# The last mixture of experts in one block: first gathers in the sort, rings of four, the bias in the row copies

## The chip, the core and the metric

The kernel runs on one core of a Trainium2 chip. The metric is the device time of one execution in microseconds (us). Engines: TensorE (PE; PEld is its weight load), VectorE (DVE), ScalarE (ACT), GpSimd (POOL), and SyncE (SP), which here only issues DMAs.

## The reference

Eight layers work on x, 8 batches of 256 tokens with 256 features: four times an attention over a context, then a feed-forward layer, each on a layer norm of x and added to it. The change is in the last layer, a mixture of experts (8 experts, two chosen by each token):

```python
gate_probs = softmax(x @ gate_w + gate_b)
weights, selected = top_k(gate_probs, 2);  weights = weights / sum(weights)
comb = zeros((n, 8)).at[arange(n)[:, None], selected].set(weights)
h = gelu(einsum('nd,edf->enf', x, w1) + b1)      # 256 -> 1024
expert_out = einsum('enf,efd->end', h, w2) + b2  # 1024 -> 256
out = einsum('ne,end->nd', comb, expert_out)
x = x + out
```

## The kernel before

`program` runs the layers one after another. All of x lies in SBUF as `c.X`: 16 tiles of 128 tokens. In the two mixtures (`moe_gated_ffn`, tiles named f1; `moe_gelu_ffn`, f3) the 4096 pairs of token and expert are sorted by expert into NG = 39 tiles of 128 rows, each of one expert. The profile leaves numbers out of names: f_rows_in is f1's or f3's `XG`, by its line.

`moe_gelu_ffn` has four stages, each a block (a block ends when all engines have arrived there; without `no_gpsimd_drain=True` GpSimd is drained first).

1. `transpose_x` normalises x, stores its rows to DRAM (`XN`) and computes the routing logits.
2. `dispatch` sorts. `Router.pick` finds both choices of each token; products on TensorE and steps on VectorE give each pair its place; TensorE's 32 products at L2612 list the tiles' rows (semaphore `listed`). VectorE makes from them `token_at` (which row of XN each row of a tile is) and `result_at` (where its result goes). Before it does, `Router.weigh` makes the choices' weights. With `transposed`, TensorE (`turn_pe`) and ScalarE (`turn_act`) then turn the weights into `combT`, for the bias. Meanwhile SP loads `W2` (`load`, 8 DMAs of 1 MB). The first mixture shares this function and passes `first_rows`, with which GpSimd gathers the first four tiles inside the sort.
3. The mixture's block runs `piped_tiles`: for each tile `g`, GpSimd gathers 128 rows from DRAM into `XG` (`move_rows`, ring of 2), TensorE turns them (`turn`), multiplies them by the expert's first matrix (`up`), and, after ScalarE's gelu, by the second (`down`); VectorE copies the expert's first matrix to a fixed place (`copy_w`) and the result out of PSUM (`copy_y`); GpSimd scatters it to DRAM (`YS`), 4 tiles behind the gathers. Each tile takes 16 products in `up`, 2 in `turn` and 8 in `down`, each of two passes in f32. TensorE's loop body holds 2 tiles; in the first mixture's loop, ring of 4, it holds 4.
4. `combine`, a block of its own: SP reads the results back (8 DMAs of 512 KB), TensorE makes the bias of every token from `combT`, and VectorE adds, for two tiles of tokens at a time, the bias (L2782) and 2 x 2 weighted rows (L2789); SP stores the output of each such pair.

## Time and profile before

| | us |
|---|---|
| median of 3 runs | 1805.18 (1804.78 to 1806.4) |
| the profiled execution | 1805.82 |
| its span, first to last instruction | 1804.0 |
| TensorE busy | 1616.8 (90%) |
| VectorE busy | 959.3 (53%) |
| ScalarE busy | 562.8 (31%) |
| GpSimd busy | 613.1 (34%) |

All starts below are in us from the span's start. Busy shares are over the whole span, in which the stages have different limits; so what a stage waits for is read from its own stretch.

### The profile page before, as it was taken

What the parts mean: (1) busy time and instruction counts of PE and PEld (TensorE: products, weight loads), DVE (VectorE), ACT (ScalarE), POOL (GpSimd) and SP (SyncE); (2) the same over time, 40 slices, a digit from 0 to 9 for tenths busy, and PEclk for the clock granted to TensorE, in tenths of its full rate; (3) what the DMA queues carried; (4) which work ended last, traced back from release to release, by engine and by line L of the source; (5) the groups of instructions that cost most, each with busy time, mean ns of one, the idle gap of its engine ahead of it and who ended that gap; (6) DMA issues with size and microseconds to landing.
All of it is one profiled execution on the core that took longest, in us unless ns stands there. A gap on an engine that the chain in (4) does not pass through costs nothing. (4 is left out here: it accounts for less than half of the span.)

```text
span 1804.0 us, 27260 instructions
## 1 busy us (share of the span) xinstructions
PE 1616.8 (90%) x9970; PEld 1198.3 (66%) x9971; DVE 959.3 (53%) x1685; ACT 562.8 (31%) x1156; POOL 613.1 (34%) x464
## 2 busy tenths in 40 slices
PE   8899779798999999889997979999989739999995
PEld 4466567667878888657755644555547529999993
DVE  2599778845666666462358933233359762222224
ACT  3332244331111111323324544222125413333330
POOL 0045523304444444126732402333314212333330
PEclk9999979999999999999998999999999969999996
DMA  6200000040000000132330020000030141111114
GB/s 205 67 18 27 9 1 0 19 169 1 1 1 1 1 1 1 65 121 93 102 124 1 1 108 1 1 1 1 1 158 31 47 198 32 35 38 35 38 29 149
DMA packets 35816, 87.10 MB, mean 48 GB/s; under 512 B 5008, under 2 KB 22032, under 8 KB 33168
## 3 DMA queue, kind: packets, MB, share of 16 engines
q1 hardware_dynamic: 28240, 65.43, 10.3%
q0 software_dynamic: 7488, 20.46, 3.6%
q8 instruction: 60, 0.98, 0.2%
q14 instruction: 28, 0.23, 0.0%
HBM read 69.35 MB, written 16.52 MB: 48 GB/s over the span
## 5 line engine op out<-in xcount | busy, mean ns | idle before, releaser
L703 PE MATMUL a_staging<-a_xT,a_M 128*128 128x256 f32 x768 | 172.9, 386 | 8.2 <-DVE a_V L847 7.5
L703 PEld LDWEIGHTS a_staging<-a_xT,a_M 128*128 128x128 f32 x768 | 143.5, 193 | 36.4 <-DVE a_V L847 10.3
L896 POOL TENSOR_TENSOR a_rotated<-a_U,a_V 128x512 f32<-128x512 f32 x96 | 122.6, 1278 | 118.9 <-DVE a_V L847 118.9
L2876 PEld LDWEIGHTS f_up<-f_rows_t,f_w_static 128*128 128x128 f32 x1248 | 146.7, 193 | 1.9
L2876 PE MATMUL f_up<-f_rows_t,f_w_static 128*128 128x128 f32 x1248 | 146.8, 276 | 0.0
L2920 ACT ACTIVATE f_hidden<-f_up,f_w_static 128x128 f32<-128x128 f32 x312 | 89.2, 369 | 176.6 <-PE f_up L2876 176.6
L2887 PE MATMUL f_down<-f_w,f_hidden 128*128 x624 | 141.0, 379 | 0.0
L2887 PEld LDWEIGHTS f_down<-f_w,f_hidden 128*128 128x128 f32 x624 | 115.6, 190 | 14.2
L2948 DVE COPY f_rows_out<-f_down 128x256 f32<-128x256 f32 x39 | 16.6, 425 | 191.2 <-PE f_down L2887 191.2
L2716 POOL DMA_INDIRECT f_results<-f_rows_out,f_result_at x39 | 64.0, 1642 | 125.6 <-DVE f_rows_out L2948 125.6
L2422 DVE TENSOR_TENSOR f_eg<-f_gate_p,f_base_gate 128x512 f32<-128x512 f32 (+1 forms) x48 | 31.0, 646 | 139.9 <-PE f_up_p L2179 120.2
L1220 POOL TENSOR_TENSOR a_S<-a_S,a_rc 128x1024 f32<-128x1024 f32 x32 | 60.2, 1903 | 129.0 <-DVE a_rc L1176 129.0
L844 DVE TENSOR_TENSOR a_U<-a_staging,a_trig 128x512 f32<-128x512 f32 x96 | 66.2, 689 | 56.4 <-PE a_staging L703 56.4
L2487 POOL TENSOR_TENSOR f_eh<-f_es,f_eu 128x512 f32<-128x512 f32 (+1 forms) x48 | 56.5, 1177 | 61.5 <-ACT f_es L2398 53.3
L2471 POOL TENSOR_TENSOR f_base_h<-f_base_s,f_base_up 128x512 f32<-128x512 f32 (+1 forms) x24 | 28.4, 1184 | 142.0 <-ACT f_base_up L2352 90.7
L806 ACT ACTIVATE a_PT<-a_turned 128x512 f32<-128x512 f32 x32 | 17.3, 596 | 176.3 <-PE a_turned L752 176.3
L1514 POOL TENSOR_TENSOR f_squares<-f_hidden 128x512 f32<-128x512 f32 x32 | 42.9, 1342 | 84.5 <-DVE f_hidden L1473 84.5
L899 POOL TENSOR_TENSOR a_S<-a_S,a_rc 128x1024 f32<-128x1024 f32 x16 | 30.1, 1902 | 121.2 <-DVE a_rc L864 121.2
L475 POOL TENSOR_TENSOR a_S<-a_S,a_rc 128x1024 f32<-128x1024 f32 x16 | 32.3, 2042 | 110.8 <-DVE a_rc L438 110.8
L2942 DVE COPY f_w_static<-f_w 128x2056 f32 x39 | 48.2, 1238 | 37.6 <-issue 27.3
L2707 POOL DMA_INDIRECT f_rows_in<-f_rows,f_token_at x39 | 39.0, 1001 | 75.8 <-PE f_rows_p L2867 33.8
L338 PE MATMUL a_scores<-a_keys,a_xT 128*128 128x512 f32 x128 | 58.2, 608 | 1.4 <-ACT a_xT L385 1.4
(379 smaller groups left out, 3585.0 us busy)
## 6 DMA issues: line engine op xcount, KB each, us to landing
f_w<-in_f_w SPq DMA_DIRECT2D x8, 1028.0 KB, 12.0
f_rows_back<-f_results SPq DMA_DIRECT2D x16, 512.0 KB, 8.5
f_w<-in_f_w SPq DMA_DIRECT2D x8, 1024.0 KB, 11.8
a_raw<-in_a_raw SPq DMA_DIRECT2D x8, 768.0 KB, 4.5
a_raw<-in_a_raw SPq DMA_DIRECT2D x8, 576.0 KB, 4.8
f_rows<-f_xn SPq DMA_DIRECT2D x8, 512.0 KB, 3.0
f_raw<-in_f_w SPq DMA_DIRECT2D x8, 384.0 KB, 3.1
f_w_expert<-in_f_we SPq DMA_DIRECT2D x1, 2816.0 KB, 10.9
```

Source lines behind the costliest of these rows:

```text
L338: ins = nc.tensor.matmul(self.SC[:, t, half * 512:(half + 1) * 512], xT[:, k, t * P:(t + 1) * P], self.KP[:, k, b, half * 512:(half + 1) * ...
L703: ins = nc.tensor.matmul(self.STG[:, i % 2, ab * SQ:(ab + 1) * SQ], self.M[:, k, ab, ch * P:(ch + 1) * P], xT[:, b % 2, k, :], start=(k == ...
L844: nc.vector.tensor_tensor(U[:, u], q, tr[:, 0:2, :], ALU.mult).then_inc(r_products, 1)
L896: nc.gpsimd.tensor_tensor(QR[:, ch], U[:, u], V[:, u], ALU.add).then_inc(r_done, 1)
L1220: self.nc.gpsimd.tensor_tensor(S3, S3, self.rc[:, p, t, :, None].to_broadcast([P, H, L]), ALU.mult).then_inc(self.divided, 1)
L1514: nc.gpsimd.tensor_tensor(SQH[:, p, :], HS[:, p, :], HS[:, p, :], ALU.mult).then_inc(sq_done, 1)
L2487: nc.gpsimd.tensor_tensor(self.HE[:, e, 0:w], self.SG[:, e, 0:w], self.UU[:, e, 0:w], ALU.mult).then_inc(self.eh_done, 1)
L2716: nc.gpsimd.indirect_dma_start(YS, bass.IndirectOffsetOnAxis(ap=result_at[:, t:t + 1], axis=0), YB[:, t % 2, :], None).then_inc(y_stored[t ...
L2876: ins = nc.tensor.matmul(PH[:, p, ch * P:(ch + 1) * P], WS[:, p, k * GELU_F + ch * P:k * GELU_F + (ch + 1) * P], XGT[:, p, k * P:(k + 1) * ...
L2887: ins = nc.tensor.matmul(PY[:, p, 0:D], HS[:, p, ch * P:(ch + 1) * P], w2.rearrange("p a d -> p (a d)"), start=(ch == 0), stop=(ch == n_ch ...
L2920: nc.scalar.activation(HS[:, p, ch * P:(ch + 1) * P], PH[:, p, ch * P:(ch + 1) * P], ACT.Gelu_apprx_tanh, bias=b1).then_inc(h_done, 1)
L2942: nc.vector.tensor_copy(WS[:, p, :], W1[:, ds(e, 1), :].rearrange("p a d -> p (a d)")).then_inc(w_copied, 1)
```

## The change

- `dispatch`, for both mixtures: `router.weigh` and the reductions to `weight` stand behind `token_at` and `result_at`.
- In f3 the bias of the experts is loaded on all partitions (`B2`, 1 MB, a ninth DMA behind W2) and added where a tile's result leaves PSUM (`add_bias`). `combT`, `turn_pe`, `turn_act` and the bias products are gone.
- f3's first four gathers are issued in the sort (`first_rows`). `XG` and `YB` become rings of four, scatters run 6 tiles behind the gathers, the loop bodies of all engines hold 4 tiles.
- The sum stands in the mixture's block, on SP and VectorE, behind a semaphore `results_stored`. The rows come back into memory of W2, in 16 DMAs of 256 KB.
- Semaphores: those of the third attention and f2 are retired and cleared by GpSimd at the start of the fourth attention.

```diff
-    def __init__(self, c, ctx, name, PL, renorm, bias=None, transposed=False, into=None):
+    def __init__(self, c, ctx, name, PL, renorm, bias=None, into=None):
...
-                if router.transposed:
-                    router.turn_act(act)
...
-                router.weigh(dve)
-                for ch in range(CHOICES):
-                    v.tensor_reduce(weight[:, ch * NT:(ch + 1) * NT], comb[:, :, (2 + ch) * E:(3 + ch) * E],
-                                    AX.X, ALU.add)
...
                 link(v.tensor_tensor(result_at[:], ef[:], free[:], ALU.add))
+                router.weigh(dve)
+                for ch in range(CHOICES):
+                    v.tensor_reduce(weight[:, ch * NT:(ch + 1) * NT], comb[:, :, (2 + ch) * E:(3 + ch) * E],
+                                    AX.X, ALU.add)
...
-        combT = sb("comb_t", [4 * E, NT * P])
-        comb = sb("comb4", [P, NT, 4 * E])
+        XG, B2 = sb("rows_in", [P, RING, D]), sb("bias_down", [P, E, D])
+        gathered, y_stored = c.f3_gathered, c.f3_stored
+
+        def gather(token_at, g):
+            nc.gpsimd.indirect_dma_start(XG[:, g % RING, :], None, XN, bass.IndirectOffsetOnAxis(
+                ap=token_at[:, g:g + 1], axis=0)).then_inc(gathered[g % RING], 16)
+
+        def first_rows(token_at):
+            for g in range(RING):
+                gather(token_at, g)
+
         with nc.psum_tensor("f3_logits", [P, TPB, NBLK, EW], F32) as PL:
...
+                sp.dma_start(B2[:], d["f3_b2"]).then_inc(w_loaded, 16)
+
+            router = lambda tmp: Router(c, tmp, "f3", by_tokens(PL), renorm=True, bias=small[:, KC * EW:KC * EW + E])
+            token_at, result_at, _, expert_of, weight = dispatch(c, ctx, "f3", router, loads=load, first_rows=first_rows)
         with ExitStack() as m:
             mb = lambda n, s: m.enter_context(nc.sbuf_tensor(f"f3_{n}", s, F32))
             ps = lambda n, s: m.enter_context(nc.psum_tensor(f"f3_{n}", s, F32))
-            XG, XGT, WS = mb("rows_in", [P, 2, D]), mb("rows_t", [P, 2, D]), mb("w_static", [P, 2, GELU_STATIC])
-            HS, YB = mb("hidden", [P, 2, n_ch * P]), mb("rows_out", [P, 2, D])
+            XGT, WS = mb("rows_t", [P, 2, D]), mb("w_static", [P, 2, GELU_STATIC])
+            HS, YB = mb("hidden", [P, 2, n_ch * P]), mb("rows_out", [P, RING, D])
+            YG = W2[:, :, 0:CHOICES * 2 * D].rearrange("p b (c t d) -> p b c t d", c=CHOICES, t=2)
             PX, PH, PY = ps("rows_p", [P, 2, 512]), ps("up", [P, 2, n_ch * P]), ps("down", [P, 2, 512])
-            gathered, y_stored = [sem("gathered0"), sem("gathered1")], [sem("y_stored0"), sem("y_stored1")]
-            y_free = sem("y_free")
+            y_free, results_stored = sem("y_free"), sem("results_stored")
+            back, used, stored = [sem(f"back{b}") for b in range(NB)], sem("back_used"), sem("out_stored")
...
-            with nc.Block() as block:
+            with nc.Block(no_gpsimd_drain=True) as block:
                 @block.gpsimd
                 def _(pool):
-
-                    credit(pool, x_read, 2)
-                    credit(pool, y_free, 2)
-                    move_rows(nc, pool, 4, XN, XG, gathered, x_read, token_at, YB, YS, y_stored, y_free, y_copied,
-                              result_at)
+                    credit(pool, y_free, RING)
+                    lag = RING + 2
+                    landed = lambda t: pool.wait_ge(y_stored[t % RING], 16 * (t // RING + 1))
+                    for g in range(RING, NG + lag):
+                        if g < NG:
+                            pool.wait_ge(x_read, g - RING + 1)
+                            gather(token_at, g)
+                        t = g - lag
+                        if t >= 0:
+                            if t >= 2:
+                                landed(t - 2)
+                                pool.sem_inc(y_free, 1)
+                            pool.wait_ge(y_copied, 2 + t + 1)
+                            nc.gpsimd.indirect_dma_start(YS, bass.IndirectOffsetOnAxis(ap=result_at[:, t:t + 1], axis=0),
+                                                         YB[:, t % RING, :], None).then_inc(y_stored[t % RING], 16)
+                    landed(NG - 2)
+                    landed(NG - 1)
+                    pool.sem_inc(results_stored, 1)
+
+                @block.sync
+                def _(sp):
+                    sp.wait_ge(results_stored, 1)
+                    for b in range(NB):
+                        for ch in range(CHOICES):
+                            r = (ch * NT + 2 * b) * P
+                            sp.dma_start(YG[:, b, ch], YS[r:r + 2 * P].rearrange("(t p) d -> p t d", p=P)
+                                         ).then_inc(back[b], 16)
+                    for b in range(NB):
+                        sp.wait_ge(used, 2 * CHOICES * (b + 1))
+                        sp.dma_start(out[b].rearrange("(t p) d -> p t d", p=P), c.X[:, 2 * b:2 * b + 2, :]
+                                     ).then_inc(stored, 16)
+                    sp.wait_ge(stored, 16 * NB)
 
                 @block.tensor
                 def _(pe):
-                    pe.wait_ge(w_loaded, 2 * 16 * E)
+                    pe.wait_ge(w_loaded, all_loaded)
...
-                    def turn(g, i, p):
-                        pe.wait_ge(gathered[p], 16 * i + 16)
+                    def turn(g, i, q):
+                        p = q % 2
+                        pe.wait_ge(gathered[q], 16 * i + 16)
                         for k in range(KC):
-                            ins = nc.tensor.transpose(PX[:, p, k * P:(k + 1) * P], XG[:, p, k * P:(k + 1) * P],
+                            ins = nc.tensor.transpose(PX[:, p, k * P:(k + 1) * P], XG[:, q, k * P:(k + 1) * P],
                                                       c.ident[:])
...
+                    piped_tiles(pe, first, step, 2, RING)
...
-                    def copy_y(g, i, p):
+                    def add_bias(g, q):
+                        e = which(dve, g)
                         dve.wait_ge(y_free, g + 1)
                         dve.wait_ge(down_done, g + 1)
-                        nc.vector.tensor_copy(YB[:, p, :], PY[:, p, 0:D]).then_inc(y_copied, 1)
+                        nc.vector.tensor_tensor(YB[:, q, :], PY[:, q % 2, 0:D],
+                                                B2[:, ds(e, 1), :].rearrange("p a d -> p (a d)"), ALU.add
+                                                ).then_inc(y_copied, 1)
 
...
+                    piped_tiles(dve, first, step, 2, RING)
+
+                    for b in range(NB):
+                        dve.wait_ge(back[b], 16 * CHOICES)
+                        for ch in range(CHOICES):
+                            for i in range(2):
+                                t = 2 * b + i
+                                if ch:
+                                    dve.wait_ge(used, 4 * b + 1 + i)
+                                nc.vector.scalar_tensor_tensor(
+                                    c.X[:, t, :], YG[:, b, ch, i, :], weight[:, ch * NT + t:ch * NT + t + 1],
+                                    c.X[:, t, :], ALU.mult, ALU.add).then_inc(used, 1)
 
...
-        combine(c, "f3", YS, weight, bias=(combT, small[0:4 * E, KC * EW + E:]), out=out)
...
             lora_ffn(c, d)
+            retire(c)
...
-    b2 = np.concatenate([np.zeros((2 * E, D), np.float32), g("L3_ffn_b2"), g("L3_ffn_b2")])
-    d["f3_small"] = rows(by_k(padded(g("L3_ffn_gate_w"))), np.broadcast_to(g("L3_ffn_gate_b"), (P, E)), b2)
+    d["f3_b2"] = np.broadcast_to(g("L3_ffn_b2").reshape(-1), (P, E * D)).reshape(P, E, D)
+    d["f3_small"] = rows(by_k(padded(g("L3_ffn_gate_w"))), np.broadcast_to(g("L3_ffn_gate_b"), (P, E)))
```

The order of VectorE's instructions at the end of f3's sort before the change. `f_sorting` is the PSUM tile that TensorE's list lies in, `f_weight` the choices' weights:

```order
L1717 TENSOR_TENSOR f_probs<-f_probs,f_route_inv 128x128
L1719 TENSOR_TENSOR f_comb<-f_first_at,f_probs 128x16x8
L1719 TENSOR_TENSOR f_comb<-f_second_at,f_probs 128x16x8
L2685 TENSOR_REDUCE f_weight<-f_comb 128x16 x2
L2688 COPY f_expert_f<-f_sorting 128x39
L2689 SCALAR_TENSOR_TENSOR f_expert_f<-f_sorting,f_expert_f 128x39
L2690 TENSOR_SCALAR f_second<-f_sorting 128x39
L2691 SCALAR_TENSOR_TENSOR f_token_at<-f_second,f_expert_f 128x39
```

And with the change, from there to the end of the sort:

```order
L2646 SCALAR_TENSOR_TENSOR f_token_at<-f_second,f_expert_f 128x39
L2648 TENSOR_SCALAR f_free<-f_sorting 128x39
L2649 TENSOR_TENSOR f_free<-f_free,sort_const 128x39
L2650 TENSOR_TENSOR f_result_at<-f_expert_f,f_free 128x39
L1710 TENSOR_TENSOR f_rest<-f_first_at,f_second_at 128x128
L1711 TENSOR_TENSOR f_rest<-f_rest,f_probs 128x128
L1712 TENSOR_REDUCE f_route_max<-f_rest 128x16
L1713 RECIPROCAL f_route_inv<-f_route_max 128x16
L1714 TENSOR_TENSOR f_probs<-f_probs,f_route_inv 128x128
L1716 TENSOR_TENSOR f_comb<-f_first_at,f_probs 128x16x8
L1716 TENSOR_TENSOR f_comb<-f_second_at,f_probs 128x16x8
L2653 TENSOR_REDUCE f_weight<-f_comb 128x16 x2
```

The weights moved from ahead of the token list to the end. GpSimd's rows at the same place, before (a branch stands where a block ends or begins):

```order
L2573 TENSOR_TENSOR f_id_parts<-f_id_parts,sort_const 128x16x39 x2
L2561 UNCONDITIONAL_BRANCH
L2851 UNCONDITIONAL_BRANCH
L2707 DMA f_rows_in<-f_rows,f_token_at 128x256 x5
L2716 DMA f_results<-f_rows_out,f_result_at 9088x256
```

And with the change:

```order
L2536 TENSOR_TENSOR f_id_parts<-f_id_parts,sort_const 128x16x39 x2
L2709 DMA f_rows_in<-f_rows,f_token_at 128x256 x4
L2524 UNCONDITIONAL_BRANCH
L2743 UNCONDITIONAL_BRANCH
L2709 DMA f_rows_in<-f_rows,f_token_at 128x256 x3
L2758 DMA f_results<-f_rows_out,f_result_at 9088x256
```

Four gathers moved ahead of the block's end, and the first scatter follows the seventh gather, not the fifth. VectorE's rows from the last tile to the sum, before (f_bias is the bias of two tiles of tokens in PSUM):

```order
L2948 COPY f_rows_out<-f_down 128x256 x3
L2850 UNCONDITIONAL_BRANCH
L2776 UNCONDITIONAL_BRANCH
L2782 TENSOR_TENSOR X<-X,f_bias 128x512
L2789 SCALAR_TENSOR_TENSOR X<-f_rows_back,f_weight,X 128x256 x4
L2782 TENSOR_TENSOR X<-X,f_bias 128x512
```

And with the change (f_w is W2, which now holds the rows read back):

```order
L2740 TENSOR_LOAD f_expert_of
L2740 ISA x2
L2868 ISA
L2868 TENSOR_TENSOR f_rows_out<-f_down,f_bias_down 128x256
L2891 SCALAR_TENSOR_TENSOR X<-f_w,f_weight,X 128x256 x32
L2742 UNCONDITIONAL_BRANCH
```

The block's end between tiles and sum is gone, as are the eight additions of the bias; each tile's copy became an addition with a register load ahead of it.

## Rows read from the trace of the kernel before

**Rows 1.** Busy time by stretch (windows): engines, granted clock, DMA share, GB/s.
```profile
...
1445.00:1470.00 25.00, 4.54 (x34) 3.41 (x33) 21.25 (x54) 2.96 (x3) 2.43 (x2) 0.59 0.82 336
1484.00:1767.70 283.70, 283.68 (x1948) 267.22 (x1946) 61.94 (x75) 101.04 (x351) 98.01 (x74) 0.99 0.11 35
1767.70:1777.70 10.00, 0.00 (x0) 0.00 (x0) 0.42 (x1) 0.00 (x0) 0.97 (x1) 0.62 0.04 13
1777.70:1804.00 26.30, 14.63 (x32) 10.12 (x32) 18.24 (x40) 0.00 (x0) 0.00 (x0) 0.50 0.73 239
...
```

**Rows 2.** Timeline, end of the sort to the first product of the mixture.
```profile
...
1469.69 0.96 PE L2612 MATMUL f_sorting<-f_id_parts,f_at_lane 128*128 128x117 bf16 x8 [0.17 <-DVE f_at_lane L2675]
...
1470.71 0.29 DVE L1713 TENSOR_TENSOR f_rest<-f_first_at,f_second_at 128x128 f32<-128x128 f32 x1
...
1473.22 0.19 DVE L2688 COPY f_expert_f<-f_sorting 128x39 f32<-128x39 f32 x1
...
1473.91 0.20 DVE L2691 SCALAR_TENSOR_TENSOR f_token_at<-f_second,f_expert_f 128x39 uint32<-128x39 f32 x1
...
1476.55 0.59 ACT L1742 ACTIVATE f_comb_t<-f_pcomb 32x512 f32<-32x512 f32 x1 [0.27 <-PE f_pcomb L1735]
1478.30 1.59 POOL L2707 DMA_INDIRECT f_rows_in<-f_rows,f_token_at  x1 [13.38 <-SPq L2850]
1478.54 2.38 DVE L2942 COPY f_w_static<-f_w 128x2056 f32 x2 [3.85 <-issue]
...
1481.67 0.69 PE L2867 MATMUL f_rows_p<-ident,f_rows_in 128*128 128x128 f32 x2 [5.16 <-DMA f_rows_in<-f_rows,f_token_at]
...
1483.87 8.65 PEld L2876 LDWEIGHTS f_up<-f_rows_t,f_w_static 128*128 128x128 f32 x64
...
```

**Rows 3.** The sort block's end (line view), last mixture.
```profile
...
L2561 DVEq EVENT_SEMAPHORE  x2: 21/21/21, 1475.0 to 1477.4; - x2
...
```

**Rows 4.** The same line for the first mixture's sort.
```profile
...
L2561 POOLq EVENT_SEMAPHORE  x2: 17/17/17, 812.6 to 812.7; - x2
...
```

**Rows 5.** Timeline of the first mixture around that block end.
```profile
...
809.54 1.14 POOL L1889 DMA_INDIRECT f_rows_in<-f_rows,f_token_at  x1 [0.16 <-issue]
...
813.15 0.41 PE L1972 MATMUL f_rows_p<-ident,f_rows_in 128*128 128x128 f32 x2 [1.73 <-PEq L2561]
813.50 0.94 POOL L1889 DMA_INDIRECT f_rows_in<-f_rows,f_token_at  x1 [0.30 <-issue]
...
```

**Rows 6.** Timeline of one tile in the steady loop.
```profile
...
1503.73 0.42 DVE L2948 COPY f_rows_out<-f_down 128x256 f32<-128x256 f32 x1 [5.06 <-PE f_down L2887]
...
1504.99 1.48 DVE L2942 COPY f_w_static<-f_w 128x2056 f32 x1 [0.83 <-issue]
...
1510.71 3.73 PE L2876 MATMUL f_up<-f_rows_t,f_w_static 128*128 128x128 f32 x32
...
```

**Rows 7.** A pass of the loop at L1411, same columns as rows 1.
```profile
...
270.90:297.60 26.70, 23.59 (x132) 19.88 (x133) 22.81 (x33) 11.89 (x19) 10.73 (x8) 1.00 0.00 0
...
```

**Rows 8.** Timeline, the last scatter.
```profile
...
1768.49 0.97 POOL L2716 DMA_INDIRECT f_results<-f_rows_out,f_result_at  x1 [2.48 <-DVE f_rows_out L2948]
```

**Rows 9.** The mixture block's end (line view): count, ns min/median/max, start.
```profile
...
L2850 POOLq DRAIN  x1: 6421/6421/6421, 1771.1 to 1771.1; - x1
...
```

**Rows 10.** Timeline of the sum.
```profile
...
1777.74 8.63 SPq L2755 DMA_DIRECT2D f_rows_back<-f_results  x8
...
1783.66 1.67 DVE L2789 SCALAR_TENSOR_TENSOR X<-f_rows_back,f_weight,X 128x256 f32<-128x256 f32 x4 [3.10 <-DMA f_rows_back<-f_results]
1785.25 0.68 DVE L2782 TENSOR_TENSOR X<-X,f_bias 128x512 f32<-128x512 f32 x1
...
```

**Rows 11.** Landing times of the eight loads back (L2755).
```profile
...
DMA to landing us min/median/max: 4.5/8.5/9.6
```

**Rows 12.** Landing times of the eight stores of the output (L2759).
```profile
...
DMA to landing us min/median/max: 2.1/3.0/6.6
```

**Rows 13.** Stretch in the sum with loads and stores in flight.
```profile
...
1786.00:1788.00 2.00, 2.00 (x6) 1.33 (x4) 2.00 (x5) 0.00 (x0) 0.00 (x0) 0.50 1.08 352
...
```

More of the change, by code:

```diff
@@ L1641 @@
 class Router:
-    def __init__(self, c, ctx, name, PL, renorm, bias=None, transposed=False, into=None):
+    def __init__(self, c, ctx, name, PL, renorm, bias=None, into=None):
         nc = c.nc
         sb = lambda n, s: ctx.enter_context(nc.sbuf_tensor(f"{name}_{n}", s, F32))
-        self.c, self.PL, self.renorm, self.bias, self.transposed = c, PL, renorm, bias, transposed
-        self.comb = into[0] if into else sb("comb", [P, NT, 4 * E])
-        self.combT = into[1] if into else sb("combT", [4 * E, NT * P]) if transposed else None
+        self.c, self.PL, self.renorm, self.bias = c, PL, renorm, bias
+        self.comb = into if into is not None else sb("comb", [P, NT, 4 * E])
         self.S3 = [P, NT, E]
@@ L2833, in load @@
                     sp.dma_start(W2[:, e, :], d["f3_w2"][e]).then_inc(w_loaded, 16)
-            router = lambda tmp: Router(c, tmp, "f3", by_tokens(PL), renorm=True, bias=small[:, KC * EW:KC * EW + E],
-                                        transposed=True, into=(comb, combT))
-            token_at, result_at, _, expert_of, weight = dispatch(c, ctx, "f3", router, loads=load)
+                sp.dma_start(B2[:], d["f3_b2"]).then_inc(w_loaded, 16)
+            router = lambda tmp: Router(c, tmp, "f3", by_tokens(PL), renorm=True, bias=small[:, KC * EW:KC * EW + E])
+            token_at, result_at, _, expert_of, weight = dispatch(c, ctx, "f3", router, loads=load, first_rows=first_rows)
         with ExitStack() as m:
@@ L2895, in first, with step @@
                         up(0, 0)
-                    def step(g, i, p):
+                    def step(g, i, q):
                         if exists(g + 1):
-                            up(g + 1, 1 - p)
+                            up(g + 1, (q + 1) % 2)
                         if exists(g + 2):
-                            turn(g + 2, i + 1, p)
-                        down(g, p)
-                    piped_tiles(pe, first, step, 2)
+                            turn(g + 2, i + (q + 2) // RING, (q + 2) % RING)
+                        down(g, q % 2)
+                    piped_tiles(pe, first, step, 2, RING)
                 @block.scalar
@@ L2908, in copy @@
                     def copy(g, p):
[L2909 removed]
+                        act.wait_ge(x_read, g + 1)
                         nc.scalar.activation(XGT[:, p, :], PX[:, p, 0:D], ACT.Copy).then_inc(xt_copied, 1)
@@ L2926, in first, with step @@
                         gelu(0, 0)
-                    def step(g, i, p):
+                    def step(g, i, q):
                         if exists(g + 1):
-                            gelu(g + 1, 1 - p)
+                            gelu(g + 1, (q + 1) % 2)
                         if exists(g + 2):
-                            copy(g + 2, p)
-                    piped_tiles(act, first, step, 2)
+                            copy(g + 2, q % 2)
+                    piped_tiles(act, first, step, 2, RING)
                 @block.vector
                 def _(dve):
-                    dve.wait_ge(w_loaded, 2 * 16 * E)
+                    dve.wait_ge(w_loaded, all_loaded)
                     def copy_w(g, p):
@@ L3040, in program @@
         c.f1_stored = [ctx.enter_context(nc.semaphore(f"f1_stored{p}")) for p in range(RING)]
+        c.f3_stored = [ctx.enter_context(nc.semaphore(f"f3_stored{p}")) for p in range(RING)]
+        c.f3_gathered = [ctx.enter_context(nc.semaphore(f"f3_gathered{p}")) for p in range(RING)]
         c.f1_gathered = [ctx.enter_context(nc.semaphore(f"f1_gathered{p}")) for p in range(RING)]
```

110 lines of the change are left out of this document (6 added, 104 removed).

## The prediction, written before the changed kernel ran

> **What bounds the kernel now.** I read the page first: TensorE is busy 90% of the span, which says nothing of one stage. So I cut the last layer into stretches [rows 1]. In the mixture's loop, 1484.0 to 1767.7, TensorE is busy 283.68 of 283.7 us: nothing but fewer or faster products shortens it. On both sides TensorE has nothing or little to do, and there time is spent in a chain of small steps. The reader should see three such places.
>
> First, the timeline from the sort's end to the first product [rows 2]. The list that TensorE makes ends at 1469.69 + 0.96 = 1470.65, but VectorE works on the weights from 1470.71 and reads the list only at 1473.22, 2.51 later; `token_at` is done at 1474.11. The block ends for all at 1477.4, after ScalarE's last copy for the bias (to 1477.14), though VectorE had arrived at 1475.0 [rows 2, 3]. The first gather starts at 1478.30, its rows are there at 1481.67 (3.37 later), and `up` starts at 1483.87, behind the second tile.
>
> Second, the loop's end. The last scatter starts at 1768.49 [rows 8]. GpSimd reaches the block's end at 1771.1, behind its wait for that scatter, so the scatter took 2.6; then GpSimd drains for 6.42 [rows 9], and SP's first load is issued at 1777.74 [rows 10].
>
> Third, the sum, from there to 1804.0: 26.3 us. Data is there for VectorE at 1783.66, 5.9 after the issue. Then a pair of token tiles takes 1.59 for the weighted rows (1785.25 - 1783.66), and 0.68 for the bias [rows 10].
>
> **The change, part by part.** *Token list ahead of the weights.* It moves `token_at` 2.5 earlier, to 1471.6, since TensorE's list is done at 1470.65. VectorE's work is the same, so it still arrives at 1475.0. In the first mixture the same edit is worth nothing: its first gather starts 0.16 behind GpSimd's own product, with no wait for VectorE [rows 5]; that product is the cover.
>
> *No turning of the weights.* ScalarE and TensorE have nothing behind the list. The block ends when VectorE arrives: 1475.0 + 0.2 = 1475.2, 2.2 earlier. The condition is that GpSimd, with four gathers, isn't later. In the first mixture GpSimd was through the block's end at 812.7 [rows 4], and its fourth gather started at 813.50 [rows 5]: its queue runs 0.8 ahead of the work. There four gathers started 1.32 apart. From 1471.6 + 0.3 = 1471.9 (0.3 is the pause that rows 5 show ahead of a gather) the fourth starts at 1475.9, 0.7 behind 1475.2: just hidden.
>
> *First product.* TensorE's first turn started 0.45 behind the block's end in the first mixture (813.15 - 812.7) [rows 4, 5], so at 1475.65; the rows are there at 1471.9 + 3.37 = 1475.3. The second tile's come 1.3 to 1.9 later (1.9 is the first gather's 1.59 [rows 2] and the pause 0.3), at 1476.6 to 1477.2. VectorE starts its first weight copy 1.14 behind the block's end (1478.54 - 1477.4), so at 1476.34, and needs 1.19 (half of 2.38) [rows 2, 3]: 1477.5. `up` starts at about 1477.7. Gain 1483.87 - 1477.7 = **6.2**. If the data were never late, VectorE's copy alone allows 6.4; if the block had to wait until all four gathers ran at 1.9 each, it would end at 1479.5 and `up` start at 1481.9: 2.0. The far end is less likely, as rows 4 and 5 show the queue ahead of the work.
>
> *B2's load* stands behind W2's. 336 GB/s over 25 us [rows 1] are the 8.4 MB of W2, so it has landed by 1470.0 at the latest; 1 MB more at that rate is 3.1, so 1473.1. The sort's 5 us after 1470 hide it; uncovered it would cost its 3.1.
>
> *The loop.* Same products, so 0. `add_bias` reads one operand from PSUM and one from SBUF. Not shown at 256 columns; it lies between the copy's 0.42 and the 0.68 of 512 columns [rows 6, 10]. Its register load comes ahead of the wait for `down`, in which VectorE sits idle for 5.06. The weight copy ends at 1506.47 and TensorE wants it at 1510.71 [rows 6]: 4.2 of cover. Uncovered, 0.3 on 39 tiles would be 12 us. Once, on the last tile, up to 0.26 lies on the path; I take 0.1. The rings of four and the two tiles more of lag only loosen waits that TensorE doesn't have.
>
> *No drain.* SP waits for `results_stored`, which GpSimd gives where it now starts to drain: 1771.1 instead of 1777.74. Gain 6.6, less the 0.1: **6.5**. A drain that waits for nothing else can't be refunded: the scatters are awaited before it.
>
> *The sum.* The first two loads are together 512 KB, which landed in 4.5 at best [rows 11], so VectorE starts 4.6 behind SP. Eight times 1.59 is 12.7, with the last instruction's tail 0.1: VectorE ends 17.4 behind SP (23.7 now). Now the DMA engines: 26.3 x 239 GB/s = 6.29 MB in and out [rows 1]; with both in flight they moved 352 GB/s [rows 13], so 17.9 us. Before and after it lie 5.9 less the 3.0 that the first 1.05 MB took: 2.9. So the last store can't have landed before 20.8 behind SP, while VectorE's end and the fastest store (2.1) [rows 12] and the last 0.3 of the block give 19.8. The later counts: 20.8. The bias additions are thus removed, 5.4 of VectorE's time, but the DMAs take over. Gain 26.3 - 20.8 = **5.5**. Bounds: 6.5 if the DMAs hide; 0 if they moved only the mean 239 GB/s, a rate that has VectorE's pace in it, so I stay near 352.
>
> *Clearing the retired semaphores* is one instruction of GpSimd at the start of the fourth attention, where it waits for VectorE. I put 0.
>
> **Sum.** 6.2 + 6.5 + 5.5 = 18.2. The profiled execution took 1805.82 (span 1804.0, 1.8 around it): 1787.6. The median of the runs is 0.64 below it, so I predict **1787.0**.
>
> **Rivals.** *A, the gathers hold the sort's block.* Against row 2's 1.59, the gathers of the first mixture took 0.94 to 1.14 when VectorE was idle [rows 5]. Here three run beside VectorE's weights. At a pitch of 1.9 the fourth starts at 1477.6, GpSimd arrives 0.8 before, at 1476.8, and 1.6 is lost: 1788.6; with the far bound above 1791.2. For it speaks the 1.59 beside the weight copy; against it, that those are 128x2056 copies and these are operations of 0.29.
> The Trainium skill ("SBUF — State Buffer", section "SBUF: two separate sides") says that GpSimd can't write descriptors while VectorE holds the ports that they share, which a large f32 copy does and, against a GpSimd operation that reads SBUF, one with two SBUF operands too. By it the weights' additions and products would hold the gathers up as well; the longer 1.59 agrees with it.
>
> *B, the sum is carried by the DMAs more than I reckon.* The stores queue behind 4.2 MB of loads in one queue. At 310 GB/s instead of 352 the 6.29 MB take 20.3: 2.4 more, 1789.4. For it: the slowest store took 6.6 [rows 12]. Against it: 352 is from just such a stretch.
>
> *C, slower: TensorE's loop body no longer stays loaded.* In the loop, 1948 products' passes and 1946 weight loads are 100 a tile [rows 1]; the body grows from 200 to 400 of them. If the nine passes each had to fetch again, and each fetch cost what a gather takes from start to data, 3.4 [rows 2], that is 31: 1817.6. It decides the sign from 18.2 / 9 = 2.0 a pass. Against it: another loop has 132 + 133 = 265 in a pass, and no DMA at all ran in it [rows 7]. Between 265 and 400 no row says anything.
> The Trainium skill ("Runtime: NRT & Kernel Launch", section "Instruction fetch mechanics") says that a taken branch to outside of the loaded pages stalls for a fetch, and that pages are of 256 instructions; it gives TensorE room for 2048, by which 400 stay loaded. Rows 7 agree as far as they go.
>
> *D, no change:* the gain is lost to both A's far bound and a sum at the stretch's mean rate, 2.0 + 6.5 + 0 = 8.5, and the rest to a longer tile: 0.25 us on 39 tiles, from a late weight copy. Within 0.2%, which is 3.6 us and about what a measurement of this kernel can tell from no change.
>
> **How the numbers follow.** Forecast 75% (own range 1785.0 to 1789.0), A 10%, B 8%, C 4%, D 3%. A and B lie on the slow side and up to 1791; below, VectorE's and the stores' limits leave at most 0.2 + 1.0 more, and the profiled one's distance from the median is 0.6. Range 1784.5 to 1791.0. Faster by over 0.2%: forecast, A and B, 93%; same 3%; slower 4%.
>
> **What would show it.** In the trace after: the first gather at about 1471.9; `up` at about 1477.7; a steady tile as long as before (283.7 over 39); SP's first load 2.6 behind the last scatter; VectorE's first weighted rows 4.6 behind that; 32 of them in 12.8; the end 20.8 behind SP, with stores landing later than 2.1 after issue. I am wrong if GpSimd reaches the sort's end after VectorE, if a tile gets longer, if GpSimd's queue still drains ahead of SP, or if the groups of rows wait for data.

## The result, and the profile after

| | before | after |
|---|---|---|
| median of 4 runs each, same chip | 1805.09 (1804.78 to 1806.4) | 1789.76 (1789.01 to 1791.03) |
| the profiled execution | 1805.82 | 1791.03 |
| its span | 1804.0 | 1787.4 |

The ratio is 0.9914, 95% interval 0.9897 to 0.9932: 15.3 us faster by the medians, 16.6 by the profiled spans. The sort's last product ends at 1468.6 to 1471.5 in the profiled executions below, whatever the edit behind it, so the head is read from the list's end on, and the sum from SP's first load on.

The stretches of after (windows: from the list to `up`, `up` of tiles 0 and 1, the loop, the sum; the number behind the five engines is the granted clock of TensorE, 0.50 for 1.2 GHz and 1.00 for 2.4 GHz), for [rows 1]:

```profile
...
1470.90:1477.90 7.00, 1.36 (x5) 0.58 (x4) 5.09 (x19) 1.23 (x3) 4.73 (x4) 0.50 0.20 56
1477.90:1488.00 10.10, 10.03 (x65) 10.06 (x66) 2.30 (x2) 4.25 (x13) 2.52 (x3) 0.70 0.14 41
1488.00:1763.20 275.20, 275.13 (x1884) 258.68 (x1882) 60.67 (x74) 95.91 (x337) 92.52 (x71) 1.00 0.11 34
...
1766.50:1787.40 20.90, 0.00 (x0) 0.00 (x0) 12.84 (x32) 0.00 (x0) 0.00 (x0) 0.52 0.92 301
...
```

TensorE is still never idle in the loop. The stretch between it and SP's first load has gone from 10.0 to 3.3, the sum from 26.3 to 20.9. The granted clock in the second row, 0.70, is the surprise. The timeline, for [rows 2]:

```profile
...
1470.01 0.97 PE L2573 MATMUL f_sorting<-f_id_parts,f_at_lane 128*128 128x117 bf16 x8 [0.17 <-DVE f_at_lane L2634]
...
1471.08 0.20 DVE L2643 COPY f_expert_f<-f_sorting 128x39 f32<-128x39 f32 x1
...
1472.26 1.01 POOL L2709 DMA_INDIRECT f_rows_in<-f_rows,f_token_at  x1 [7.01 <-DVE f_token_at L2646]
...
1476.09 1.85 POOL L2709 DMA_INDIRECT f_rows_in<-f_rows,f_token_at  x1 [0.30 <-issue]
...
1476.59 2.38 DVE L2861 COPY f_w_static<-f_w 128x2056 f32 x2 [1.41 <-issue]
...
1477.97 10.19 PE L2796 MATMUL f_up<-f_rows_t,f_w_static 128*128 128x128 f32 x64 [0.97 <-DVE f_w_static L2861]
...
1488.00 0.38 PE L2787 MATMUL f_rows_p<-ident,f_rows_in 128*128 128x128 f32 x2
...
```

The list ends at 1470.98 and VectorE reads it 0.10 later (2.57 before); the first gather starts at 1472.26 (predicted 1471.9), and TensorE's turn stands at 1475.71:

```profile
...
1475.71 0.66 PE L2787 MATMUL f_rows_p<-ident,f_rows_in 128*128 128x128 f32 x2 [4.73 <-PEq L2524]
...
```

The block's end in the line view (two mixtures in one row; the last start is the one to read), for [rows 3, 4]:

```profile
...
L2524 DVEq EVENT_SEMAPHORE  x4: 21/21/21, 804.7 to 1475.5; - x4
...
L2524 POOLq EVENT_SEMAPHORE  x4: 17/17/17, 813.1 to 1475.4; - x4
...
```

GpSimd is there at 1475.4, no later than VectorE at 1475.5, although its fourth gather starts only at 1476.09. `up` starts at 1477.97, 6.1 earlier than the first product of `up` before. But the first 64 passes, `up` of tiles 0 and 1, take 10.19. Before they took 8.63:

```profile
...
1484.08 8.63 PE L2876 MATMUL f_up<-f_rows_t,f_w_static 128*128 128x128 f32 x64
...
1492.55 0.38 PE L2867 MATMUL f_rows_p<-ident,f_rows_in 128*128 128x128 f32 x2
...
```

So tile 2's turn, the first thing that repeats with the loop, comes at 1488.00 instead of 1492.55: 4.55 of the 6.1 are left. The end of the loop, for [rows 8, 10]:

```profile
...
1756.06 7.07 PE L2807 MATMUL f_down<-f_w,f_hidden 128*128 x32
...
1764.05 0.97 POOL L2758 DMA_INDIRECT f_results<-f_rows_out,f_result_at  x1 [2.48 <-DVE f_rows_out L2868]
1766.50 8.80 SPq L2770 DMA_DIRECT2D f_w<-f_results  x16
1769.88 1.67 DVE L2891 SCALAR_TENSOR_TENSOR X<-f_w,f_weight,X 128x256 f32<-128x256 f32 x4 [6.11 <-DMA f_w<-f_results]
1772.74 11.17 DVE L2891 SCALAR_TENSOR_TENSOR X<-f_w,f_weight,X 128x256 f32<-128x256 f32 x28 [1.19 <-DMA f_w<-f_results]
...
```

The last product ends at 1763.13 (1767.68 before), again 4.55 earlier: between it and tile 2's turn lie 275.13 in both kernels, and a tile of the loop takes 7.24 in both. SP issues 2.45 behind the last scatter (9.25 before). VectorE has its first rows 3.4 behind SP, waits 1.19 once more, then does 28 operations without a gap and ends at 1783.91, 17.4 behind SP. Landing times of the 16 loads and of the 8 stores, for [rows 11, 12]:

```profile
...
DMA to landing us min/median/max: 2.7/5.7/6.8
```

```profile
...
DMA to landing us min/median/max: 3.0/5.9/6.7
```

The fastest store now takes 3.0 (2.1 before) and the median one 5.9 (3.0 before), which fits stores that stand behind loads still in flight. And the rates, as in [rows 13]:

```profile
...
1767.00:1769.00 2.00, 0.00 (x0) 0.00 (x0) 0.00 (x0) 0.00 (x0) 0.00 (x0) 0.54 0.68 208
1771.00:1773.00 2.00, 0.00 (x0) 0.00 (x0) 0.81 (x3) 0.00 (x0) 0.00 (x0) 0.50 1.01 298
1776.00:1779.00 3.00, 0.00 (x0) 0.00 (x0) 3.00 (x8) 0.00 (x0) 0.00 (x0) 0.50 1.10 352
...
```

The account in the span: 4.55 for the head, 6.69 between the last product and SP's first load, 5.36 for the sum, together 16.6.

### The profile page after: what moved, and what is told of

It is laid out like the page before. It is cut to its first block and busy times, and to the rows that moved or that the text cites. A ratio compares the mean times of both kernels' runs of the same rounds, so it can differ in the third digit from the quotient of the medians.

```text
span 1787.4 us, 27254 instructions
## 1 busy us (share of the span) xinstructions
PE 1601.2 (90%) x9922; PEld 1188.0 (66%) x9923; DVE 953.0 (53%) x1677; ACT 560.6 (31%) x1152; POOL 611.5 (34%) x464
## 5 line engine op out<-in xcount | busy, mean ns | idle before, releaser
L2868 DVE TENSOR_TENSOR f_rows_out<-f_down,f_bias_down 128x256 f32<-128x256 f32 x39 | 16.5, 424 | 193.8 <-PE f_down L2807 193.8
```

## The experiments

Theory 1 at the outset: the gain is the three terms of the prediction, and what is missing, 1.56 us, is lost since `up` begins at a low granted clock. The rivals: something else holds `up`'s first passes (e3, e9); the head's gain is the list's place alone or the gathers' alone (e2, e8); the drain is only paid elsewhere (e1, e4); the ring and the longer body matter (e5); the sum is bound by VectorE, or by how its loads are issued (e6, e12, e10). All numbers of one profiled execution each, in us; tile 2's turn is counted from the end of the list's last product.

| kernel | list's end | tile 2's turn behind it | first 64 passes (up of tiles 0 and 1) | SP behind last scatter | sum, SP to end | time, median of 4 or more | ratio to before |
|---|---|---|---|---|---|---|---|
| before | 1470.65 | 21.90 | 8.63 | 9.25 | 26.26 | 1805.09 | |
| after | 1470.98 | 17.02 | 10.19 | 2.45 | 20.90 | 1789.76 | 0.9914 |
| e1 | 1469.73 | 21.93 | 8.69 | 2.81 | 26.29 | 1799.29 | 0.9962 |
| e2 | 1470.37 | 17.60 | 9.53 | 2.45 | 20.62 | 1789.68 | 0.9911 |
| e3 | 1469.30 | 17.00 | 10.17 | 2.44 | 21.40 | 1788.5 | 0.9905 |
| e4 | 1469.46 | 17.01 | 10.18 | 2.60 | 21.37 | 1790.71 | 0.9917 |
| e5 | 1470.30 | 17.03 | 10.20 | 2.47 | 21.25 | 1789.9 | 0.9913 |
| e6 | 1470.82 | 17.01 | 10.18 | 2.46 | 21.16 | 1790.36 | 0.9915 |
| e8 | 1468.64 | 20.76 | 9.81 | 2.46 | 21.08 | 1793.74 | 0.9935 |
| e9 | 1471.52 | 14.46 | 7.38 | 2.55 | 21.01 | 1787.79 | 0.9897 |
| e10 | 1470.20 | 17.01 | 10.19 | 2.46 | 20.57 | 1788.51 | 0.9897 |
| e11 | 1469.79 | 14.48 | 7.38 | 2.45 | 20.43 | 1785.72 | 0.9888 |
| e12 | 1470.95 | 17.02 | 10.20 | 2.62 | 23.16 | 1791.09 | 0.9919 |

Each ratio is to runs of the kernel before on the same chip; their medians lay between 1805.09 and 1806.5, so the times of different rows compare less well than the ratios. The interval of each ratio is about 0.0018 to each side (3.3 us; e1 0.001), so differences of 1 or 2 us between the variants are read from the stages: the head's figure repeats within 0.03 where the edit doesn't touch it, the sum's less well: it took 20.6 to 21.4 in the seven kernels that have it as in after (after, e2 to e5, e8, e9).

**e1, the drain alone** (on the kernel before):

```diff
-            with nc.Block() as block:
+            with nc.Block(no_gpsimd_drain=True) as block:
```

> The kernel before with one edit: the mixture's block of the last layer doesn't drain GpSimd at its end. Theory 1 (the drain of 6.42 us stood on the path, and is worth that whatever else changes): SP's first load comes about 2.7 behind the start of the last scatter instead of 9.25, the span falls by 6.4 to about 1797.6, the time to about 1798.7. Rival (the drain covered something else that must be waited for, such as the scatters' landing or TensorE's or VectorE's arrival): under 3 us of gain.

```profile
...
1767.60 0.97 POOL L2716 DMA_INDIRECT f_results<-f_rows_out,f_result_at  x1 [2.48 <-DVE f_rows_out L2948]
1770.41 7.33 SPq L2755 DMA_DIRECT2D f_rows_back<-f_results  x8
...
```

SP comes 2.81 behind the last scatter, 6.44 sooner, and the sum is as long as before: the drain's 6.4 are shown to be a term of its own. The time fell by 7.1, the expectation had 6.4 to 6.5; the rest lies outside this stage.

**e2, the weights ahead of the list again** (on after, as all that follow):

```diff
+                router.weigh(dve)
+                for ch in range(CHOICES): v.tensor_reduce(weight[...], ...)
                 link(v.tensor_copy(ef[:], PL[:, 1, :]))
...
-                router.weigh(dve)
-                ...
```

> The changed kernel with the choices' weights ahead of the token list again, in both mixtures. Theory 1 (the token list's place decides when the first rows are there): the first gather moves 2.5 later, to 1474.8, its rows land near 1478.1, TensorE's first turn moves from 1475.7 to 1478.1 and up from 1478.0 to about 1479.6; the span grows by 1 to 2, not by 2.5, since VectorE's weight copy alone holds up to 1478.0. Rival (the sort's end is set by VectorE alone and the gathers have slack): no change.

```profile
...
1474.09 1.01 POOL L2709 DMA_INDIRECT f_rows_in<-f_rows,f_token_at  x1 [9.46 <-DVE f_token_at L2650]
...
1475.41 0.96 POOL L2709 DMA_INDIRECT f_rows_in<-f_rows,f_token_at  x1 [0.30 <-issue]
...
1478.61 9.53 PE L2796 MATMUL f_up<-f_rows_t,f_w_static 128*128 128x128 f32 x64
...
```

The first gather starts 3.72 behind the list and no longer 1.28, but `up` only 8.24 behind it in place of 6.99, as it stands behind the turn of the second tile, whose gather started at 1475.41. And those 1.25 arrive as 0.58 at tile 2's turn, since the passes take 9.53 and not 10.19. The order of the list is worth 0.6 here, not the 1 to 2 that were expected, and no time of an execution can tell it (1789.68 against 1789.76).

**e8, the first gathers in the mixture's block:**

```diff
-            ... = dispatch(c, ctx, "f3", router, loads=load, first_rows=first_rows)
+            ... = dispatch(c, ctx, "f3", router, loads=load)
...
                 def _(pool):
                     credit(pool, y_free, RING)
...
+                    first_rows(token_at)
```

> The changed kernel with its first four gathers issued at the head of the mixture's block and no longer in the sort; everything else as it is (one block from the sort on, list ahead of the weights, bias in the row copies). Theory 1 (the gathers in the sort are what lets TensorE turn tile 0 at 1475.7, 0.3 us behind the barrier): the first gather starts behind the barrier, at about 1474 (VectorE is done with the weights then), its rows land 2.1 us later and TensorE turns tile 0 at about 1476.5; gathers stand beside the two 128x2056 copies (1.5 to 2.0 each), so the second turn comes near 1478.5 and not at 1476.3; up(0) starts 1 to 2 us later, half of it given back by the clock, time +0.5 to +1.5. Rival (the weight copy of 2.4 us hides the gathers anyway, up(0) waits for the weights): up(0) starts as in the changed kernel, no change.

```profile
...
1473.94 1.66 POOL L2709 DMA_INDIRECT f_rows_in<-f_rows,f_token_at  x1 [11.04 <-POOLq L2524]
...
1477.45 0.69 PE L2788 MATMUL f_rows_p<-ident,f_rows_in 128*128 128x128 f32 x2 [8.81 <-DMA f_rows_in<-f_rows,f_token_at]
...
1479.28 0.69 PE L2788 MATMUL f_rows_p<-ident,f_rows_in 128*128 128x128 f32 x2 [1.14 <-DMA f_rows_in<-f_rows,f_token_at]
...
1479.76 1.49 PE L2797 MATMUL f_up<-f_rows_t,f_w_static 128*128 128x128 f32 x6
...
```

Tile 2's turn is 3.74 later, time about 4: more than either side expected. The expectation took 2.1 from a gather's start to its rows; it is 3.5 here and 3.4 in [rows 2]. Both gathers stand beside the weight copies (1.66 and 1.55), so the second tile's rows come at 1479.28 and `up` 11.1 behind the list. Nor did the clock give half of it back, as expected: `up` starts 4.1 later and the turn still comes 3.7 later, since the granted clock rises later too:

```profile
...
1482.00:1484.00 2.00, 2.00 (x11) 2.00 (x11) 0.00 (x0) 0.59 (x3) 0.45 (x1) 0.50 0.35 119
1484.00:1486.00 2.00, 2.00 (x16) 2.00 (x15) 0.00 (x0) 0.56 (x3) 0.00 (x0) 0.75 0.00 0
...
```

It was 0.50 until 1485.0, 16.4 behind the list. Most of the head's gain of 4.9, from the list on, is these gathers.

**e3, TensorE kept busy in two pieces:** 14 spare transposes of `ident` behind the list, 3 behind the second turn.

```diff
+                    for n in range(14):
+                        nc.tensor.transpose(spare_psum[:, 0:P], c.ident[:], c.ident[:])
...
                         turn(1, 0, 1)
+                        for n in range(3):
+                            nc.tensor.transpose(PY[:, 1, 0:P], c.ident[:], c.ident[:])
                         up(0, 0)
```

> The changed kernel with useless work for TensorE in its idle time: 14 transposes of the identity behind the token list in the sort, and 3 between the second tile's turn and the first up; nothing reads them. The first two tiles' 64 passes took 10.2 us in the changed kernel and 8.6 before, the granted clock being 0.50 until 1484 in the one and until 1487 in the other. Theory 1 (the clock rises only after TensorE has been busy for a time, and the change took away the turning of the weights that kept it busy): the 64 passes take 7.5 to 8.6 and the span falls by 1.6 to 2.7. Rival (the passes are slow for another reason, such as the weight copies or gathers beside them): they stay at 10.2 and the span is the same or up to 1 longer.

```profile
...
1469.00:1470.50 1.50, 1.50 (x11) 1.50 (x9) 1.25 (x8) 0.00 (x0) 0.00 (x0) 0.50 0.00 0
1473.20:1475.20 2.00, 0.92 (x7) 0.71 (x7) 0.59 (x3) 0.42 (x2) 1.70 (x2) 1.00 0.42 119
1475.40:1476.20 0.80, 0.06 (x1) 0.00 (x0) 0.80 (x2) 0.78 (x2) 0.80 (x1) 0.50 0.00 0
...
```

The granted clock was 0.50 beside the first spare transposes, 1.0 while TensorE was busy 0.92 of 2.0 us, fell to 0.50 at 1475.4, and was at 0.50 when `up` began at 1476.29. The passes took 10.17: neither the 7.5 to 8.6 of theory 1 nor any gain at the turn (17.00 against 17.02), as the rival had it. But the trace shows that the edit had not put the clock up at `up`'s start, so it could not decide between the two. So the next experiment left no pause.

**e9, no pause:** 26 behind the list, 2 between the turns, 10 ahead of `up(0)`, otherwise e3's edit.

> The changed kernel with 38 spare 128x128 transposes on TensorE whose result nobody reads, so that it is hardly idle between the token list and up(0): 26 behind the list (e3 had 14, and its granted clock rose and fell back to 0.50 at 1475.4, when TensorE had been mostly idle for 3 us), 2 between the turns of tiles 0 and 1, 10 ahead of up(0). Theory 1 (up's first 64 passes took 10.2 us because they began at a granted clock of 0.50): up(0) starts at a granted clock of 1.0, its 64 passes take 7 to 7.6 us, and tile 2's turn comes 2.3 to 2.9 us earlier seen from the list's end (14.1 to 14.7 us behind it, where the changed kernel has 17.0); time 1786.5 to 1787.5 against 1789.7. Rival (something other than the clock holds up's first passes, such as the second weight copy or ScalarE's first copies): 64 passes still take about 10 us, no gain; dummies may then cost up to 1 us.

```profile
...
1478.77 7.38 PE L2800 MATMUL f_up<-f_rows_t,f_w_static 128*128 128x128 f32 x64 [0.34 <-DVE f_w_static L2869]
...
1485.98 0.38 PE L2791 MATMUL f_rows_p<-ident,f_rows_in 128*128 128x128 f32 x2
...
```

```profile
...
1478.80:1486.10 7.30, 7.30 (x66) 7.30 (x67) 2.18 (x2) 3.68 (x13) 2.02 (x2) 1.00 0.13 37
...
```

`up` runs at a granted clock of 1.0 from its first pass, takes 7.38, and tile 2's turn comes 14.46 behind the list, 2.56 sooner, in spite of `up` starting 0.26 later. The theory's three stage figures hold, and the missing 1.56 is the clock. The time, 1787.79, is 0.3 above the range expected; the list ended 0.5 later than in after.

**e4, the drain at the end of the program** (`nc.Block()` for the last block):

> The changed kernel whose last block drains GpSimd at its end, as the last block did before. The changed kernel's execution took 2.4 more than its span in the median, and the profiled one before 1.8. Theory 1 (GpSimd's drain was left out of the block and now lies outside the span): the span stays at 1787.4, since the drain hides behind the sum, and the time falls by 0.5 to 1.8. Rival (the difference is scatter between executions): both the same within 0.5.

```profile
...
L2742 POOLq DRAIN  x1: 6417/6417/6417, 1765.2 to 1765.2; - x1
...
```

The drain costs the same 6.42, but from 1765.2 on it lies beside the sum. The time was expected to fall by 0.5 to 1.8 and didn't (1790.71 against 1789.76; the ratio is the same within its interval). In after's four runs what lies outside the span was 3.6, 2.1, 2.1 and 1.8: the profiled run's 3.6 is scatter.

**e5, rings of two and loop bodies of two tiles** (`RING` replaced by 2 in this mixture):

> The changed kernel with the last mixture's rings of two buffers and loop bodies of two tiles, as before the change (two gathers in the sort in place of four, scatters 4 tiles behind the gathers); all the rest as changed. Theory 1 (TensorE never waits for a gather or a row copy in the loop, and up(0) needs two tiles' rows only): up(0) within 0.3 us of the changed kernel's 6.99 us behind the list, tiles of 7.245, time 1789 to 1790.5. Rival (the ring of four is what keeps the gathers in time): tiles longer by 0.1 us or more, time over 1793.

The tiles are as long as before (275.14 from tile 2's turn to the last product) and the sum of 21.25 is within its spread: the rings of four and the body of 400 TensorE instructions neither gain nor cost.

**e6, a spare VectorE copy per pair in the sum; e12, the bias addition's work per pair:**

```diff
+                    dve.wait_ge(down_done, NG)
                     for b in range(NB):
+                        nc.vector.tensor_copy(XGT[:, 0, :], c.X[:, 2 * b, :])    # e6
+                        nc.vector.tensor_tensor(XGT[:], c.X[:, 2 * pair:2 * pair + 2, :],
+                                                PX[:, :, 0:D], ALU.add)          # e12, pair = (b + 4) % NB
                         dve.wait_ge(back[b], 16 * CHOICES)
```

> The changed kernel with one more VectorE copy of 128x256 per pair of tiles in the closing sum (8 in all, into a buffer that nobody reads any more). Theory 1 (the sum is bound by its transfers, VectorE waits for each pair's rows): the 8 copies, 3 to 4 us of work, are made while VectorE waits, and the end moves by 0 to 0.7 us. Rival (VectorE's 32 multiply-additions bound the sum, 28 of them took 11.2 us without a gap longer than 0.2 us): the end moves by 8 x 0.4 = 3.2 us or more.

> The changed kernel with VectorE's bias addition of before, 128x512 with one operand in PSUM, back in the closing sum once per pair of tiles (its result goes to a buffer that nobody reads). Theory 1 (of the 5.4 us that these 8 additions took before, the gain was what VectorE's end lies ahead of the last transfers: with 8 x 0.29 us more, VectorE's end moved by 0.9 and the end by 0.3): VectorE's end lies 5 to 5.5 us later, less the 1.2 that it waits for the second pair, so 3.8 to 4.5, and the sum takes 24 to 25 us from SyncE's issue, with stores landing in 2 to 3 us again. Rival (the sum is bound by its transfers): 20.9 to 22.

```profile
...
1766.64 8.35 SPq L2770 DMA_DIRECT2D f_w<-f_results  x16
...
1771.87 0.68 DVE L2886 TENSOR_TENSOR f_rows_t<-X,f_rows_p 128x512 f32<-128x512 f32 x1
...
1785.56 1.66 DVE L2893 SCALAR_TENSOR_TENSOR X<-f_w,f_weight,X 128x256 f32<-128x256 f32 x4
```

VectorE's end behind SP and the sum's length: after 17.4 and 20.90; e6 18.5 and 21.16; e12 20.6 and 23.16. The first 1.1 us of VectorE's work move the end by 0.3, which is within the spread, the next 2.1 by 2.0. A figure with less spread is what lies between VectorE's end and the sum's: 3.4 to 3.6 in the seven kernels that have the sum as in after, 2.65 in e6, 2.58 in e12 and 2.54 before. So the last transfers have about 0.9 us in hand over VectorE, and beyond that VectorE's end is the end. e12 fell between the two expectations: the bias back in this sum costs 2.3 (1.8 to 2.5 against the seven kernels) and not the 5.4 that its eight additions took.

**e10, the second choices' loads on ScalarE's queue:**

```diff
-                        for ch in range(CHOICES):       # on SP
+                        for ch in range(1):
...
+                    act.wait_ge(results_stored, 1)      # on ScalarE
+                    for b in range(NB):
+                        r = (NT + 2 * b) * P
+                        act.dma_start(YG[:, b, 1], YS[r:r + 2 * P]...).then_inc(back[b], 16)
```

> The changed kernel with the second choices' 8 loads of the closing sum issued from ScalarE's queue, beside the first choices' 8 on SyncE's (ScalarE is done by then). Theory 1 (the sum's transfers run at 350 to 380 GB/s from 5 us on, and only their start, 208 to 298 GB/s in the first 5 us, is limited by the issue, 0.55 us each on one queue): VectorE begins 0.3 to 1.2 us earlier, the sum from SyncE's issue to the end takes 19.7 to 20.6 us and not 20.9. Rival (the start is the latency of the first transfers and not their issue, or stores and loads only share the same bandwidth in another order): no change, 20.9.

```profile
...
1765.73 4.42 SPq L2770 DMA_DIRECT2D f_w<-f_results  x8
...
1770.15 3.25 DVE L2896 SCALAR_TENSOR_TENSOR X<-f_w,f_weight,X 128x256 f32<-128x256 f32 x8 [7.16 <-DMA f_w<-f_results]
...
```

VectorE begins later (4.4 behind SP), not earlier as theory 1 had it, which fits more loads sharing the DMA engines at once; then it waits 0.23 only. The sum of 20.57 is just below the spread of the others, so a gain is possible but not shown.

**e11, e9 and e10 together:**

> The changed kernel with the two edits together that each gained: the 38 spare transposes (tile 2's turn 14.5 us behind the list where the changed kernel has 17.0) and the second choices' loads on ScalarE's queue (sum of 20.6 us where the changed kernel has 20.9). Theory 1 (the two lie in different stages and add up): tile 2's turn 14.3 to 14.7 behind the list, sum 20.4 to 20.7, time 1786.5 to 1787.5. Rival (the second queue's gain of 0.3 us is only the spread of the sum between executions, 20.6 to 21.4 so far): sum 20.8 to 21.3.

Both stages keep their gains, 14.48 and 20.43 (the shortest sum of all), and the time is 1785.72 (1784.46 to 1786.53), ratio 0.9888 (0.9871 to 0.9904): clearly faster than before. Against after the two stages are shorter by 3.0 (2.54 and 0.47, the latter about as large as the sum's spread); the medians differ by 4.0, but on different chips, and the intervals of the two ratios overlap a little (after's begins at 0.9897). The rest of the 4.0, and why the time came out below the 1786.5 to 1787.5 expected, is not shown; the profiled list ended 1.2 earlier than after's.

## Why the prediction was right, and where it was off

*The head, 6.2.* Measured: 6.1 at `up`'s start, but only 4.55 at tile 2's turn. The steps before it are right one by one: the first gather right behind the list, TensorE's turn at 1475.71 (predicted 1475.65), the weights as the last to come (`up`'s row names VectorE). The step that failed is in the part on the loop, "Same products, so 0". The products are the same, but more of the first 64 ran at the lower granted clock. Both kernels began `up` at 0.50. Before, that lasted until about 1486.8, 2.8 us into `up`:

```profile
...
1484.10:1486.80 2.70, 2.70 (x14) 2.70 (x14) 0.00 (x0) 1.67 (x2) 0.95 (x1) 0.50 0.33 102
1486.90:1492.50 5.60, 5.60 (x52) 5.60 (x52) 1.23 (x1) 3.43 (x12) 0.00 (x0) 1.00 0.00 0
...
```

```profile
...
1477.90:1483.70 5.80, 5.73 (x27) 5.76 (x28) 1.07 (x1) 1.96 (x5) 2.52 (x3) 0.50 0.25 71
1483.90:1488.00 4.10, 4.10 (x39) 4.10 (x39) 1.23 (x1) 2.29 (x8) 0.00 (x0) 1.00 0.00 0
...
```

After the change it was at 0.50 (1.2 GHz) for 5.9 us of `up`, and 3.1 us more at half speed are 1.56 lost. e9 shows that it is the clock: at 1.0 (2.4 GHz) throughout, the passes take 7.38.

The turning of the weights, which the change took away, is the obvious suspect, but the traces speak against it. Before, TensorE turned them from 1472.9 to 1476.5 and the clock did rise, but it was at 0.50 again from about 1480, ahead of tile 0's turn:

```profile
...
1477.50:1478.00 0.50, 0.00 (x0) 0.00 (x0) 0.00 (x0) 0.00 (x0) 0.00 (x0) 1.00 0.00 0
...
1483.50:1484.00 0.50, 0.40 (x2) 0.41 (x3) 0.00 (x0) 0.00 (x0) 0.08 (x1) 0.50 0.00 0
...
```

Counted from the list's end, the rise inside `up` came at 16.2 before, at 16.3 in e1 and at 16.4 in e8, which turns no weights; it came at 12.9 in after, e2 and the other variants but e9 and e11, whose `up` starts at 1.0. `up` itself started at 13.4 before, 11.1 in e8, 8.2 in e2 and 7.0 in after. So from before to after `up` moved by 6.4 and the rise by 3.3 only, and the 3.1 between them ran at half speed. The same working from before's 8.63 gives 9.6 for e2 and 9.9 for e8 (measured 9.53 and 9.81). Why the rise comes where it does is open.

*The parts of the head.* The prediction did not say what each part was worth alone. Taken out of the changed kernel one at a time, the first gathers' place in the sort is worth 3.7 (e8) and the list's place 0.6 (e2) at tile 2. Together they are 4.3 of 4.9; no run has the turning of the weights back alone, so what the earlier block's end is worth is not shown.

*B2's load and `add_bias`.* The load landed at 1471.0, 21.1 behind its issue, and was hidden as predicted. `add_bias` took 0.42 for each of the 39 tiles, as long as the copy that it replaces. The 0.1 taken for the last tile did come (the last scatter starts 0.92 behind the last product, 0.81 before), but ahead of the addition, which starts 0.22 behind the product where the copy started 0.11 behind it.

*The drain, 6.5:* measured 6.7 between the last product and SP; e1 shows 6.4 by itself. The rest goes with the sum standing in the same block: SP comes 2.81 behind the last scatter in e1, and 2.44 to 2.62 in after and its variants.

*The sum, 5.5:* measured 5.4, 20.9 long (predicted 20.8). The working holds in total and partly by luck in the middle: VectorE began 3.4 behind SP and not 4.6, then waited 1.2 for the second pair, and so ended at the 17.4 that was predicted. Of the 5.4, e12 puts 2.3 on the bias. The other 3.1 lie between before and e12: the first rows come 2.3 sooner behind SP (3.65 against 5.92 [rows 10]), and seven pairs at 2.18 in place of 2.31 are 0.9. That the rows come sooner because the first pair now needs 512 KB and not 1 MB is read from the code and was not tried by itself; the 2.31 are of a bias addition into the same X that the pair's sums then read, the 2.18 of one into another buffer. The limit by the transfers, 1.0 above VectorE's in the prediction, is 0.9 by e6 and e12.

*The time around the span:* predicted as unchanged; in after's other runs it was 1.8 to 2.1. From the predicted 1787.0 to the measured 1789.76 are 2.8: 1.6 of clock, 0.6 that the prediction took off for the median, as before, and that did not come, and some 0.6 of scatter in the early stages and around the span. The time lay in the range, but above the likeliest case's own (to 1789.0), and close to what rivals A (1788.6) and B (1789.4) would have given. That neither of them happened is read from the stages; the time alone could not tell.

*Rivals.* A did not happen. The gathers beside VectorE's weights took 0.95 to 1.01 and started 1.27 to 1.31 apart, two-operand additions and products among them. The rule cited there (the Trainium skill, "SBUF — State Buffer", section "SBUF: two separate sides") was read in the prediction as making GpSimd wait for those too, if a gather counts as an operation that reads SBUF; this trace shows no such wait, and VectorE's operations did not get longer either (0.29, as in [rows 2]):

```profile
...
1473.57 0.96 POOL L2709 DMA_INDIRECT f_rows_in<-f_rows,f_token_at  x1 [0.30 <-issue]
...
1474.17 0.29 DVE L1716 TENSOR_TENSOR f_comb<-f_first_at,f_probs 128x128 f32<-128x128 f32 x1
...
1474.84 0.95 POOL L2709 DMA_INDIRECT f_rows_in<-f_rows,f_token_at  x1 [0.30 <-issue]
```

Only beside the 128x2056 copies did they stretch, as the fourth did, to 1.85. B did not: 352 to 384 GB/s from 1773 to 1785. C did not: tiles of 7.24 with bodies of 400 products and weight loads, the same as e5's with 200, and three instruction packets in the 245 us from 1495 to 1740, which agrees with the Trainium skill's room of 2048 for TensorE ("Runtime: NRT & Kernel Launch", section "Instruction fetch mechanics"):

```profile
...
q8 instruction: 1, 0.02, 0.0%
q14 instruction: 2, 0.02, 0.0%
...
```

D had nothing for it; no tile got longer.

## What to carry to other kernels

When a run of matmuls behind a pause is moved forward, read the granted clock on both sides before carrying the old duration of its first passes over: here the rise of the clock moved by half of what `up` moved, and that took back a quarter of the head's gain. Gathers that only need indices are best issued in the block in which the indices are made, ahead of the large VectorE copies: 3.7 us here. The drain of GpSimd cost nothing that could be measured where other work lay beside it (e4), and 6.4 us where the next stage waited for it (e1).

## What was not expected of the hardware

- The granted clock can be up and gone again before it is of use: in e3 it rose behind the spare transposes, stood at 1.0 through 1473.2 to 1475.2 with TensorE busy 0.92 of 2.0 us, and was back at 0.50 by 1475.4, 0.9 before `up`. Before, it did the same behind the turning of the weights. 38 spare transposes of 6.0 us in sum (e9) won 2.6.
- Two queues move the same bytes no faster: 350 to 380 GB/s with one (after) and with two (e10), but the first pair's rows land 0.5 to 1 us later (4.3 to 4.4 behind SP, 3.4 to 3.8 with one queue).
